# Unread bfloat16 products on TensorE in the GRU and GIN node stages of a graph network kernel

## The diff under test

A helper issues n products of the bfloat16 iota tile [128 x 128] with the identity tile read as bfloat16 [128 x 256], into a PSUM bank that nothing reads. It is called ahead of the waits of TensorE's loops in the two kinds of stage.

```diff
--- before.py
+++ after.py
@@ -942,6 +942,13 @@
     stored[1].passed(16 + 16 * (UNITS // 2))
 
 
+def stay_busy(nc, mem, spare_ps, n):
+
+
+    for _ in range(n):
+        nc.tensor.matmul(spare_ps[:, 0:2 * P], mem.iota_h[:, :], mem.ident[:, :].bitcast(BF16), start=True, stop=True)
+
+
 def turn_unit(nc, mem, pe, s, i, started, copied, turned, h, turn_ps, width=C):
 
     pe.wait_ge(*unit_done(started, s, i))
@@ -1148,6 +1155,7 @@
         turn_ps = [ctx.enter_context(nc.psum_tensor(f"{tag}_turn_ps{j}", [C, UNIT * P], F32)) for j in range(2)]
         inner_ps = [ctx.enter_context(nc.psum_tensor(f"{tag}_inner_ps{j}", [hidden, UNIT * P], F32)) for j in range(2)]
         out_ps = [ctx.enter_context(nc.psum_tensor(f"{tag}_out_ps{j}", [P, UNIT * C], F32)) for j in range(2)]
+        spare_ps = ctx.enter_context(nc.psum_tensor(f"{tag}_spare_ps", [P, 512], F32))
         sem = mem.sems
         weights, started, turned, copied = sem["load"], sem["act_done"], sem["pe_done"], sem["act_done2"]
         widened, rectified, narrowed = sem["pe_done2"], sem["act_done3"], sem["pe_done3"]
@@ -1205,12 +1213,15 @@
             credit_units(pe, [turned, widened, narrowed])
             with pe.Fori(0, UNITS // 2) as i:
                 for s in range(2):
+                    stay_busy(nc, mem, spare_ps, 6)
                     turn_unit(nc, mem, pe, s, i, started, copied, turned, h[:, s, :], turn_ps[s])
                 for s in range(2):
+                    stay_busy(nc, mem, spare_ps, 4)
                     pe.wait_ge(*unit_done(copied, s, i))
                     pe.wait_ge(*unit_done(rectified, s - 2, i))
                     nc.tensor.matmul(inner_ps[s][:, :], w1_sb[:, :], h_turned[:, s, :], start=True, stop=True).then_inc(widened.sem, 1)
                 for s in range(2):
+                    stay_busy(nc, mem, spare_ps, 4)
                     pe.wait_ge(*unit_done(rectified, s, i))
                     if last:
                         pe.wait_ge(*unit_done(acc_set, s - 2, i))
@@ -1320,6 +1332,7 @@
             credit_units(pe, [turned, summed, gated])
             with pe.Fori(0, UNITS // 2) as i:
                 for s in range(2):
+                    stay_busy(nc, mem, spare_ps, 12)
                     pe.wait_ge(*unit_done(started, s, i))
                     pe.wait_ge(*unit_done(copied, s - 1, i))
                     for t in range(UNIT):
```

## The computation

```python
# GRU node update, after the segment sum of the messages
agg = jax.ops.segment_sum(messages, dst, num_segments=node_features.shape[0])
gi = agg @ w_ih.T + b_ih
gh = node_features @ w_hh.T + b_hh
i_r, i_z, i_n = jnp.split(gi, 3, axis=-1)
h_r, h_z, h_n = jnp.split(gh, 3, axis=-1)
r = jax.nn.sigmoid(i_r + h_r)
z = jax.nn.sigmoid(i_z + h_z)
n = jnp.tanh(i_n + r * h_n)
return (1.0 - z) * n + z * node_features
...
def gin_layer(x, src, dst, ew, w1, b1, w2, b2):
    msg = x[src] * ew[:, None]
    agg = jax.ops.segment_sum(msg, dst, num_segments=x.shape[0])
    h = agg + x
    h = jax.nn.relu(h @ w1 + b1)
    return h @ w2 + b2
```

## The kernel as it stood

| what | value |
|---|---|
| time, median of 3 runs | 17614.03 us (17612.32 to 17614.83) |
| the profiled execution | 17612.94 us, span 17611.1 us |
| PE busy, whole span | 9370.4 us (53%) |
| DVE, ACT, POOL busy | 44%, 14%, 67% |
| mean granted TensorE clock, whole span | 0.552 |
| GRU stage, one of 13 trips | 28.0 us (7426.2 to 7762.2 us for twelve trips) |
| first GIN node stage, one of 13 trips | 12.9 us (10084.2 to 10097.1 us) |
| third GIN node stage, one of 13 trips | 11.6 us (14918.2 to 14929.8 us) |

### One profiled run, no edit

The page is one execution under the profiler, slowest core; times in us unless marked ns, Lnnn a source line. Parts: engine busy times, 40 slices in busy tenths (PEclk is TensorE's granted clock), DMA queues, the critical chain, the costliest instruction groups (busy, mean ns, idle before and its releaser), DMA issues. The chain is left out here.

```text
span 17611.1 us, 224691 instructions
## 1 busy us (share of the span) xinstructions
PE 9370.4 (53%) x45163; PEld 8099.9 (46%) x45164; DVE 7707.4 (44%) x32010; ACT 2426.3 (14%) x5584; POOL 11791.3 (67%) x12407
## 2 busy tenths in 40 slices
PE   2433334333358888864444453333533334788886
PEld 1333333333347777744444333333333333577775
DVE  6333334333333333236666523333233332588888
ACT  0000000000012222220000000000100000366664
POOL 1777775777747777517777657777477775377774
PEclk9555556555558787655555555555555555555555
DMA  2111113111122222301111211111211112122223
GB/s 73 41 26 26 26 26 81 26 26 26 26 29 39 39 39 39 30 15 26 26 26 26 24 25 26 26 26 26 22 26 26 26 26 21 45 67 66 66 66 46
DMA packets 614835, 614.52 MB, mean 35 GB/s; under 512 B 314031, under 2 KB 374612, under 8 KB 614518
## 3 DMA queue, kind: packets, MB, share of 16 engines
q0 software_dynamic: 396752, 438.90, 15.5%
q1 hardware_dynamic: 217766, 171.81, 3.4%
HBM read 531.95 MB, written 77.83 MB: 35 GB/s over the span
## 5 line engine op out<-in xcount | busy, mean ns | idle before, releaser
L550 POOL DMA_INDIRECT gin_rows<-node_table,gin_index_now x5280 | 5017.9, 950 | 2461.8 <-issue 1603.2
L675 PE MATMUL gin_ps<-gin_rows,gin_onehot 128*128 128x64 f32 x10560 | 2594.4, 427 | 3966.6 <-DMA gin_rows<-node_table,gin_index_now 3966.6
L675 PEld LDWEIGHTS gin_ps<-gin_rows,gin_onehot 128*128 128x128 f32 x10560 | 2350.9, 328 | 4227.2 <-DMA gin_rows<-node_table,gin_index_now 3690.7
L550 POOL DMA_INDIRECT rel_rows<-relation_table,rel_index_now x3520 | 3343.8, 950 | 1329.5 <-issue 1067.8
L675 PE MATMUL rel_ps<-rel_rows,rel_onehot 128*128 128x64 f32 x7040 | 1726.2, 427 | 2757.1 <-DMA rel_rows<-relation_table,rel_index_now 2757.1
L675 PEld LDWEIGHTS rel_ps<-rel_rows,rel_onehot 128*128 128x128 f32 x7040 | 1567.0, 328 | 2916.3 <-DMA rel_rows<-relation_table,rel_index_now 2183.5
L601 DVE TENSOR_TENSOR acc<-acc,gin_ps 128x64 f32 x5280 | 1148.0, 217 | 3843.1 <-PE gin_ps L675 3842.8
L550 POOL DMA_INDIRECT msgp_rows<-message_table,msgp_index_now x1764 | 1666.8, 945 | 706.7 <-issue 521.0
L601 DVE TENSOR_TENSOR acc<-acc,rel_ps 128x64 f32 x3520 | 763.9, 217 | 2964.3 <-PE rel_ps L675 2964.1
L1515 POOL DMA_INDIRECT sheaf_rows<-sheaf_table,sheaf_index_now x1760 | 1693.9, 962 | 542.9 <-issue 518.6
L612 DVE TENSOR_SCALAR gin_onehot<-iota,gin_drel_now,gin_weight_now 128x128 f32<-128x128 f32 x5280 | 1855.1, 364 | 0.2 <-issue 0.2
(11 more groups left out here) (324 smaller groups left out, 13842.0 us busy)
## 6 DMA issues: line engine op xcount, KB each, us to landing
gin_rows<-node_table,gin_index_now POOLq DMA_INDIRECT x5280
rel_rows<-relation_table,rel_index_now POOLq DMA_INDIRECT x3520
sheaf_places<-places SPq DMA_DIRECT2D x110, 512.0 KB
relation_table<-rel_table SPq DMA_DIRECT2D x52, 1024.0 KB, 4.2
msgp_features<-in_features SPq DMA_DIRECT2D x1764, 16.0 KB
msgp_rows<-message_table,msgp_index_now POOLq DMA_INDIRECT x1764
sheaf_rows<-sheaf_table,sheaf_index_now POOLq DMA_INDIRECT x1760
node_table<-mlp_staged SPq DMA_DIRECT2D x52, 128.0 KB, 2.0
```

The lines of the kernel that those rows point to most:

```text
L550: nc.gpsimd.indirect_dma_start(out=rows[:, slot * width:(slot + 1) * width], out_offset=None, in_=table, in_offset=bass.IndirectOffsetOnAx ...
L675: ins = nc.tensor.matmul(ps[j % RING][:, u * C:(u + 1) * C], onehot[:, slot, :], rows[:, slot * C:(slot + 1) * C], start=True, stop=True)
```

## Measured

New time over old: 0.9928, so faster.

The changed kernel takes 17488.08 us (17485.78 to 17490.88, four runs) against 17614.43 us (17612.32 to 17617.23, four runs) before: ratio 0.9928, 95% interval 0.9911 to 0.9945, 126 us less.

A forecast was written before the change was run, and what follows sets the result against it. The prediction took TensorE's own products at the lower clock to set the pace in the four stages, near 850 us of 17614. Savings of 60 us in GRU and 100 in GIN, 160 together, gave 17455 us, between 17350 and 17770.

The forecast's parts named there:

- the clock can be had in these stages: GRU and three GIN stages: nothing forbids the higher clock; added products use all 128 rows and 128 columns.
- GRU would lose and regain the clock in every trip: GRU stage: nearly 3 us of idle at each trip's start drops the clock; about 23.5 us a trip, 60 us saved.
- the sum: Four changed stages: 60 us saved in GRU and 100 us in GIN, 160 us together.
- A trip at the higher clock throughout: GRU stage: real and added products halve while ACT and DVE links stay, about 18.4 us a trip.
- The loss and return of the clock: GRU stage: the clock falls and rises again in every trip, counted at 5.1 us a trip.
- GIN would hold the clock because it keeps under 1 us of idle: Three GIN stages: the higher clock mostly holds, about 9.8 us a trip, 100 us saved.
- The shortest GIN trip: GIN stages at 2.4 GHz throughout: about 8.9 us a trip, 8.3 in the last stage.
- The way to the other side: Four changed stages: clock stays at 0.50, added products are plain work, 195 us more, 17810 us; slower had chance 0.30.
- The price of one product: Added products in all four stages: one of 256 columns takes 0.21 us at 1.2 GHz, half at 2.4.
- what they were to fill: Added products fill idle at a trip's start, 4.20 us in GRU and 1.26 in GIN, and short waits between.
- the likeliest case: Whole kernel: GRU loses and regains the clock, GIN mostly holds it; 160 us saved, 17455 us; faster had chance 0.62.

## Looking back

### Why the prediction was right in its direction and where its terms were off

The main cause of the measured gain is the granted clock of TensorE, and it came from the breadth of the added products: each covers all 128 rows and 128 columns. With them the mean clock in the four stages rose from 0.50 to 0.90 (GRU), 0.83, 0.92 and 0.80 (GIN one to three). With the same products at the same places cut to 64 rows and 64 columns, PE was busy for 96 to 100% of the stages, the clock stayed at 0.50, and the kernel took 17975.1 us against 17639.83 before beside it, 335 us more; with the full-width ones it takes 126 us less. The Trainium skill, TensorE: Matmul & The Clock Gate, in Part 1 on the HAM clock gate, has two levels, 1.2 and 2.4 GHz; the trace agrees, twelve added products last 2.72 or 1.47 us.

Point by point:

- **That the clock can be had in these stages** was right. It was argued from another node stage with wider operands, 94% busy and at 1.00, against the third GIN stage, 90% busy in its window and at 0.50 (over whole trips that stage was busy for 138.89 of 138.89 us): what the products cover mattered, not only how closely they follow.
- **That GRU would lose and regain the clock in every trip, 23.5 us a trip and 60 us saved**, had the mechanism right for most trips and the size of the gain too small: 21.2 us and 86 us. The idle time at a trip's start is 2.89 us, near the 3 us expected, and in most trips the clock does fall behind it, though with the products in the GRU stage alone it stayed at 1.00 across two idle times of 2.91 us. Two terms of the sum were off, with opposite signs. A trip at the higher clock throughout took 19.7 us, not 18.4. The loss and return of the clock was counted at 5.1 us a trip and cost 1.5: the clock was away for only about 3.5 us in the trip looked at, in the cheap part with the transposes and the second dozen. With only the two dozens kept, the clock fell among the gate products as well, the mean was 0.68 and a trip 22.9 us; so the small groups between the later steps are what kept it, whether by their breadth or by the short waits they cover.
- **That GIN would hold the clock because it keeps under 1 us of idle, 9.8 us a trip and 100 us saved**, is the step that failed. GIN two came near it (10.3 us). GIN one took 11.8 and GIN three 12.0 us, the latter half a microsecond more than before (11.6), and the three together saved about 45 us. Trips at the higher clock throughout took 10.3, 9.8 and 9.7 us, which would have saved the 100; the clock did not hold. Idle time was not what decides there: the third stage has none at all and has the lowest clock, 0.80, falling behind its 1- and 64-row products. Padding the hidden layer from 64 to 128 features brought the clock of that stage to 0.95 and its trip to 9.4 us, with no change in the number of products or in the idle time; unpadded, two profiles of the same stage gave 0.80 and 0.82, 12.0 and 11.7 us. About 0.7 us of that trip's gain is shorter products at the same clock. The Trainium skill, TensorE: Matmul & The Clock Gate, section on HAM oscillation, tells of clocks lost to waits between bursts; the trace agrees in most trips of the GRU stage (a fall behind 2.89 us of idle time), but in the third GIN stage the clock fell with no wait, and there the measurement decides.
- **The shortest GIN trip, 8.9 us at the higher clock throughout and 8.3 in the last stage**, was too short: the trips that ran fully at that clock took 10.3 us in GIN one, 9.8 in GIN two and 9.7 in GIN three. The lower figure for GIN three fits only a trip with idle time to take off, which that stage does not have. Half of its 11.57 us, all of it PE's, and 28 added products of 0.107 us make 8.8. Part of the rest is in the passages from one shape to another: two products of 512 columns with 64-column weights took 1.80 us before, and 1.00 us at the higher clock up to the added product behind them, not half of 1.80.
- **The way to the other side, 17810 us if the clock stayed at 0.50**, was priced 140 us too low: the narrow products, equally long at that clock, made the case real at 335 us more than before, not 195. The price of one product, 0.21 us, was right (twelve in 2.51 us from start to start). What was wrong is what they were to fill: of 6.0 us added in a GIN trip, 5.8 to 7.1 us came on top where 3.4 to 3.9 had been counted, and of 10.2 us in a GRU trip 6.5 where 4.3 had been. A trip of the first two GIN stages had 1.26 us of idle time and one of the third none, and some 1.1 us a trip went to the passages between shapes, for which the sum had nothing.

The two errors in the likeliest case have opposite signs, 26 us more in GRU and about 55 less in GIN, and leave 17488 against the 17455 us forecast. That the total came so near is in part luck.

### What to carry to other kernels

Filler products pay only through the clock, so make them cover the whole array, and read the granted clock and the trip stage by stage: one stage here gave 86 us and another lost 5 under the same edit. Count their full duration as a cost in a stage that TensorE bounds. With the filler in place, look at real products with few rows or columns: padding a hidden layer to the full width cost no TensorE time here and shortened a stage's trip from 12.0 to 9.4 us. Padding without filler was not tried on that stage; the stage that had 128 hidden features from the start stood at 0.50 without filler.

### What the runs showed of the hardware

Not expected: the clock fell in the middle of an unbroken row of products, in the third GIN stage (eight products at 1.97 instead of 1.10 us, no idle time in the window) and in the GRU gates with the small groups left out (a pair at 0.64 instead of 0.39 us). It also stayed at 1.00 across two idle times of 2.91 us in the GRU stage. The same unchanged GIN stage one had a mean clock of 0.83 in one profile and 0.78 in another, 11.8 and 12.3 us a trip. Two 512-column products with 65*64 weights took 1.00 us up to the start of the added product behind them, with 65*128 weights 0.86, both at the higher clock. Whether rows, columns or both of the added products matter was not separated; only the quarter and the whole were tried.
